# Moving GpSimd's splits and some loads, and adding unread TensorE products in a fused attention and expert block

**Profile.** How to read it: one execution, slowest core, us unless ns; L and a number is a source line. 1 busy time by engine, 2 the same in 40 slices (tenths; PEclk the granted TensorE clock), 3 DMA queues, 4 the chain that set the end, 5 groups by cost and what they waited for, 6 DMA issues and landing times.

```text
span 157.2 us, 2773 instructions
## 1 busy us (share of the span) xinstructions
PE 111.9 (71%) x904; PEld 81.2 (52%) x904; DVE 98.7 (63%) x405; ACT 82.7 (53%) x241; POOL 28.3 (18%) x37
## 2 busy tenths in 40 slices
PE   0510699368679749509001999899999999999993
PEld 0500565246568648407001866467666766777672
DVE  0387626797905488886979868858959617522041
ACT  4025134364856686965492759681765354455330
POOL 8530031024280004000040301303140010000000
PEclk9999999965555675855855559999999999999999
DMA  4920069399600470000000000000000000200001
GB/s 127 332 92 1 0 199 304 69 153 215 231 8 4 142 128 0 0 0 6 0 0 0 0 0 4 0 0 4 0 0 0 0 2 0 71 0 0 0 0 67
DMA packets 8893, 8.50 MB, mean 54 GB/s; under 512 B 2064, under 2 KB 7184, under 8 KB 8880
## 3 DMA queue, kind: packets, MB, share of 16 engines
q1 hardware_dynamic: 8448, 7.75, 19.1%
q10 hardware_dynamic: 432, 0.58, 1.3%
HBM read 7.73 MB, written 0.59 MB: 53 GB/s over the span
## 4 chain that ended last, share of the span: by engine, by line
PE 46%; DVE 26%; ACT 16%; issue 5%; DMA 3%; POOL 2%; SPq 0%; DVEq 0%; POOLq 0%
PE bank L1472 13%; PE bank L1333 5%; PE bank L1455 4%; PE bank L1456 4%; PE bank L1457 4%; DMA xin<-x 3%; PE bank L1380 3%; ACT qk L1028 3%; PE bank L1365 2%; PE bank L1485 2%; DVE qkv L545 2%; PE bank L1288 2%; PE bank L1296 2%; ACT probT L1087 1%; DVE heads L466 1%
## 5 line engine op out<-in xcount | busy, mean ns | idle before, releaser
L1455 PE MATMUL bank<-x3hi,whi 128*128 128x512 f32 (+1 forms) x40 | 25.3, 633 | 1.2 <-ACT prob L1087 0.7
L1087 ACT ACTIVATE probT<-bank,col 128x512 f32<-128x512 f32 (+1 forms) x24 | 15.2, 640 | 13.4 <-PE bank L1457 13.3
L1472 PE MATMUL bank<-probT,wdn 128*128 128x512 f32 (+1 forms) x40 | 18.0, 543 | 0.0
L1456 PE MATMUL bank<-x3hi,wlo 128*128 128x512 f32 (+1 forms) x40 | 15.3, 384 | 0.0
L1457 PE MATMUL bank<-x3lo,whi 128*128 128x512 f32 (+1 forms) x40 | 15.3, 381 | 0.0
L1472 PE MATMUL bank<-prob,wdn 128*128 128x512 f32 (+1 forms) x32 | 14.1, 527 | 0.4 <-issue 0.4
L748 DVE SCALAR_TENSOR_TENSOR qexp<-bank,col,wrow 128x512 f32<-128x512 f32 (+1 forms) x8 | 5.3, 664 | 12.7 <-PE bank L1472 12.7
L1455 PEld LDWEIGHTS bank<-x3hi,whi 128*128 128x128 f32 x40 | 8.0, 201 | 8.7 <-issue 6.5
L1087 ACT ACTIVATE prob<-bank,col 128x512 f32<-128x512 f32 (+1 forms) x16 | 9.7, 618 | 5.0 <-PE bank L1457 5.0
L1028 ACT ACTIVATE qk<-qkv 128x128 f32<-128x128 f32 x32 | 9.4, 297 | 5.0 <-DVE qkv L545 5.0
L1246 POOL CAST whi<-wraw 128x512 fp32r<-128x512 f32 x5 | 3.1, 611 | 45.0 <-issue 30.9
(11 more groups left out here) (211 smaller groups left out, 262.4 us busy)
## 6 DMA issues: line engine op xcount, KB each, us to landing
wraw<-w_up SPq DMA_DIRECT2D x5, 256.0 KB, 3.9
wdn<-w_down SPq DMA_DIRECT2D x5, 256.0 KB, 7.9
gain<-gain_dram SPq DMA_DIRECT2D x4, 256.0 KB, 6.2
qexp<-gain_dram SPq DMA_DIRECT2D x4, 256.0 KB, 6.3
wf<-w_f SPq DMA_DIRECT2D x1, 514.0 KB, 6.2
xin<-x SPq DMA_DIRECT2D x2, 256.0 KB, 4.3
xres<-x SPq DMA_DIRECT2D x8, 64.0 KB, 4.5
out<-qexp SPq DMA_DIRECT2D x4, 128.0 KB, 1.7
```

The source lines that it names most:

```text
L1087: act(hT[k % 2][:, g, c, live(e)], bk(g, UP_BANKS[n])[:, live(e)], ACT.Gelu_apprx_tanh, bias=col[:, K_EB1 + e * FC + c:K_EB1 + e * FC + c ...
L1455: mm(z, hi[:, c * P:(c + 1) * P], xhi, start=True, stop=False)
L1456: mm(z, lo[:, c * P:(c + 1) * P], xhi, start=False, stop=False)
L1472: last = mm(y[:, live(e)], wdn[e][:, c, :], hT[k % 2][:, g, c, live(e)], start=c == 0, stop=c == FC - 1)
```

**Timings so far.**

| what | value |
|---|---|
| median of 3 runs | 159.87 us (159.39 to 160.28) |
| profiled execution, its own time | 159.03 us |
| span of its profile | 157.2 us |
| TensorE busy | 111.9 us (71%) |
| VectorE / ScalarE / GpSimd busy | 98.7 / 82.7 / 28.3 us |
| chain that ended last | PE 46%, DVE 26%, ACT 16%, issue 5%, DMA 3%, POOL 2% |

**Reference program.**

```python
ada = t_emb @ w_ada + b_ada
sh_msa, sc_msa, g_msa, sh_mlp, sc_mlp, g_mlp = jnp.split(ada, 6, axis=-1)
xn = layer_norm(logmap0(x))
xm = expmap0(xn * (1 + sc_msa) + sh_msa)
q = _to_heads(plin(xm, w_q, b_q))   # k, v likewise; plin = expmap0(logmap0(x) @ w + b)
scores = einsum('bhqd,bhkd->bhqk', qt, kt) / sqrt(HD)      # qt = logmap0(q), ...
out_h = expmap0(einsum('bhqk,bhkd->bhqd', softmax(scores), vt))
attn_out = plin(_from_heads(out_h), w_o, b_o)
x = mobius_add(residual, expmap0(g_msa * logmap0(attn_out)))
xn = layer_norm(logmap0(x)); xm = expmap0(xn * (1 + sc_mlp) + sh_mlp)
ff = plin(plin(xm, w_f1, b_f1), w_f2, b_f2)
x1 = x_in + mobius_add(x, expmap0(g_mlp * logmap0(ff)))
# second step, c = x1: gates w_be from the top 2 of 4, mask per expert
out = sum(w_be[:, e] * mask[e] * (gelu(c @ ew1[e] + eb1[e]) @ ew2[e] + eb2[e]) for e in range(4))
y = x1 + out + gelu(c @ sw1 + sb1) @ sw2 + sb2
```

**Patch.** SyncE issues all expert up loads, then the weights and the residual copy of x, without the wait in between; the 16 `xsq` transfers come after the loads of the down weights. GpSimd's first split waits until the first group's projections have been read; the split of the shared expert (4) moves behind both `place_v`; the splits of experts 1 and 2 come one after the other once the first group's head norms are summed; the last stays where it was. TensorE gets a new function `spin`, which multiplies the `ada` weights with themselves into bank 3 of a group; nothing reads the product. It runs 10 times behind `ada`, 3 times behind the first transposes, and 6 times ahead of each group's query transposes, the last two after the bank has been read.

```diff
@@ SyncE
             load_rows(R_BO, R_END)
-            load_up(0)
-            sp.wait_ge(ln_vals[0], nth(LN_VALS, "mean"))
-            for t in range(TG):
-                for b in range(BT):
-                    sp.dma_start(xsq[t * S:(t + 1) * S, b, :], st[b * S:(b + 1) * S, 0, 1, t::TG],
-                                 allow_slow_non_contiguous=True).then_inc(s["xsq_in"], 16)
-            for e in SEQ[0][1:]:
+            for e in SEQ[0]:
                 load_up(e)
...
             for e in SEQ[0]:
                 load_down(e)
+            sp.wait_ge(ln_vals[0], nth(LN_VALS, "mean"))
+            for t in range(TG):
+                for b in range(BT):
+                    sp.dma_start(xsq[t * S:(t + 1) * S, b, :], st[b * S:(b + 1) * S, 0, 1, t::TG],
+                                 allow_slow_non_contiguous=True).then_inc(s["xsq_in"], 16)
@@ GpSimd
             start()
+            p.wait_ge(s["qkv_ready"][0], TG)
             split_up(0)
-            split_up(4)
             place_v(0)
             place_v(1)
+            split_up(4)
+            p.wait_ge(s["vals"][0], nth(VALS[0], "tok"))
             split_up(1)
-            p.wait_ge(s["sq_done"][0], 2 * TG)
             split_up(2)
             p.wait_ge(s["sq_done"][0], 4 * TG)
             split_up(3)
@@ TensorE
+            def spin(g, count):
+
+                for _ in range(count):
+                    mm(bk(g, 3)[:, 0:2 * P], wada[:, 0:P], wada[:, 0:2 * P], start=True, stop=True)
+
             ada()
+            spin(0, 10)
             xn_transposed(0)
             xn_transposed(1)
+            spin(0, 3)
             norm_rows(0)
             project_first(0)
             project_last(0)
             project_first(1)
             norm_rows(1)
+            pe.wait_ge(s["qkv_ready"][0], 2)
+            spin(0, 6)
             transpose_q(0)
             project_last(1)
             transpose_k(0)
             scores(0)
+            pe.wait_ge(s["qkv_ready"][1], 2)
+            spin(1, 6)
             transpose_q(1)
```

**Estimate beforehand.** The path runs through every early stage, so TensorE's clock and VectorE's waits were taken to bound it. Terms 1.5 + 2.5 + 2.2 + 2.2 - 0.5, about 8 us off 159.87, gave 152.0 us, between 149.0 and 156.0.

**After the run.** Faster: a run takes 3.5% less time than it did.

The changed kernel takes 154.06 us (median of 4, 152.71 to 154.65) against 159.63 us (median of 4, 158.25 to 160.28): a ratio of 0.9651 (95% interval 0.9554 to 0.9747), 5.6 us less. The profiled execution took 154.59 us, its span is 152.1 us. Where a difference went is read from one trace per kernel; a microsecond between two medians is not resolved.

The account below looks back on a forecast made before the run.

Parts of the forecast that it names:

- Transposes, row sums and projections: Early stage on TensorE: at the raised clock, transposes and row sums lose about 1.5 us, projections about 2.5 us.
- GpSimd out of VectorE's way: GpSimd's subtraction leaves VectorE's start, saving 1.1 us, and another 1.1 us at the second group's head product.
- The second group's attention: Scores, values and transposes on the path from 41 to 53 us: 2 to 2.5 us less if the clock holds.
- The new order of loads: No term in the sum; only said the tiny square loads move later but still land well before 58 us.
- Collisions of the moved splits: New collisions of GpSimd's moved splits may give back 0.5 us of the gain.
- The strongest way to slower: Clock stays at 1.2 GHz, 25 products overrun TensorE's gaps by some 7 us: 165 us; slower given 0.04.

**Why the prediction was right.**

**The outcome and its main cause.** 152.0 us was forecast, in 149 to 156; it was 154.06 us, 5.6 us and 3.5% less than before. The main cause is the early stage: when the first group's query transposes begin, the traces show a lead of 4.57 us, of 5.1 at the end. Two parts make it. TensorE's clock is up earlier: the projections take 4.76 us instead of 7.49, and from the first transposes to the reading of the projections it takes 7.27 us instead of 11.22. And the rows are ready 1.77 us earlier, mostly since GpSimd no longer holds up VectorE there. With the products taken out and all else left, the lead at the query transposes was 2.15 us, so 2.42 us of it are the products', and the kernel took 156.3 us. The products put alone into the kernel before gave 158.11 us. So neither part makes the gain by itself.

That it is the clock shows in the weight loads of the projections: before, they took 317 to 337 ns until 26 us and 190 ns from there on, and the first record of the granted clock, at full speed, begins at 26.15 us; in the changed kernel all take 190 ns, and that record begins at 12.65 us. The Trainium skill, "TensorE: Matmul & The Clock Gate", section "What's actually happening", says that the slow state is the default and activity releases it; the weight loads at 333 ns before and 190 ns after agree.

**Transposes, row sums and projections, 1.5 and 2.5 us: right.** The first eight transposes and the first row sums fell from 3.80 to 2.06 us, the projections by 2.73 us.

**GpSimd out of VectorE's way, 1.1 us at the start and 1.1 us in the second group's head product: half right.** The head product fell from 1.78 to 0.69 us, and over it VectorE's lead grew from 4.59 us (54.00 instead of 58.59) to 5.93 (55.35 instead of 61.28). At the start the rows were ready 1.77 us earlier, but the first transposes began only 0.52 us earlier, since the ten products ran until 15.2 us. With the first split put back at its old place the kernel took 154.35 us, no slower than can be told. The Trainium skill, "SBUF — State Buffer", section "Who interferes with whom", states that a VectorE instruction with two SBUF inputs contends with a GpSimd instruction that reads SBUF, and that the ports they share are an exclusive lock; the 1.78 us beside a subtraction of 1.26 us and the 0.69 us without one agree.

**The second group's attention, 2 to 2.5 us: the term that was mis-sized.** From its query transposes to its end 11.88 us became 10.16, a gain of 1.72 us. The last six products, put ahead of it, ran mostly at 1.2 GHz, took 4.54 us where the gap was 2.30 us, and gave back 0.77 us of lead, so that 0.95 us were left; without them the kernel took the same 154.12 us. The prediction let the clock set this stage. It did before, when the chain of waits stood on TensorE throughout. In the changed kernel three other things do: ScalarE's and VectorE's work, on which the chain stands from 37.69 to 43.93 us; then TensorE's wait for its own instructions, 1.20 us of it on the path (before, 0.94 and 0.17 us); and the granted clock, which falls again at 43.4 us, so that the second group's weighing of v takes 2.57 us instead of 2.47. That these waits are for instructions was shown with half as many products of twice the width: they moved on by 23 and 24 matmuls, to places that the count of instructions gave beforehand (24 in both).

**The new order of loads, counted at nothing: overlooked.** The prediction saw in it only the later tiny transfers, and these did no harm: VectorE reads them at 54.00 us without a wait. With the loads alone put back the kernel took 156.72 us, outside the forecast's range: bulk loads filled the DMA engines up to 41 us, and TensorE stood 4.07 us for instructions instead of 1.04. That the result came out in the range is to that extent luck: the order that avoids this wait was part of the change, but was not counted. The products alone, in the kernel before and with its order of loads, gave only 0.7% (158.11 us) for other reasons: in its trace the waits for instructions are hardly longer (1.08 and 1.48 us against 1.04 and 1.20), but the products ran longer at the low clock, the three behind the first transposes 2.77 us instead of 1.46 and the last six 5.49 instead of 4.54, and the head product again took 1.78 us.

**Collisions of the moved splits, 0.5 us lost: not on the path.** Operations beside the new splits are stretched (the silu product of 0.19 us takes 1.15 us), but in a wait of VectorE's. What was lost instead lies behind the attention: at a low granted clock, whose phases have moved, the first group's output projection takes 2.05 us instead of 1.13, its feed-forward products 3.79 instead of 3.02. Seven more products in two later idle stretches brought the latter to 2.00 us; that kernel took 152.25 us, which is not told apart from the changed one's time.

**The strongest way to slower, 165 us with products at 1.2 GHz that overrun every gap:** it happened in part, at two of the four places. The ten products held the first transposes 1.35 us behind the rows, and the last six cost 0.77 us ahead of the second group's queries.

**What stays open.** Why the clock fell at 33.1 us in the changed kernel's trace and held to 43.0 us in the one with the first split back; the worth of the second and third split's places each, and of the new order of loads without the products, which were not tried alone; why the parts give more together than the sum of each alone; and whether the kernel at 152.25 us is faster than the changed one.

**What to carry to other kernels.**

Work that nobody reads can pay when the engine's clock is low in a stage that the path runs through; size it so that it ends at the low clock before its gap does, for what overruns delays the path (0.77 us here). Look at every idle time called "issue" on TensorE: count instructions between two of them, and keep bulk loads away from the time in which the next instructions must land. Test the parts of a change both ways, alone and taken out: here the products gave 0.7% alone and splits and loads 1.1%, together 3.5%, and putting the loads alone back cost 2.7 us.

**What the runs showed of the hardware that was not expected.**

TensorE's instructions come in transfers of 16,384 bytes, one for about 256 instructions (128 of the small matmuls with their weight loads). In the second group's attention, where 128 of these take 1.3 to 3.9 us, the transfers start 3.5 to 4.8 us apart, so TensorE outruns them and stood 0.2 to 1.8 us; in the kernel before it stood 0.94 us, at a granted clock of 0.50. Behind bulk transfers an instruction transfer came late enough for TensorE to stand 4.07 us with the loads back in their old order, and 7.08 us with fewer and wider products; with a load of 1 MB started later the 7.08 us became 1.58. The Trainium skill, "Runtime: NRT & Kernel Launch", section "Instruction fetch mechanics", has the 16 KiB blocks of 256 instructions and calls the cost of crossing a block mostly hidden; the size agrees, the cost here does not.

Few instructions decide: with three products less behind `ada`, twelve instructions, the waits in the second group's attention moved by 6 matmuls and one of 1.14 us appeared in the first group's scores. The kernel went to 157.12 us although its projections were read at 21.69 us, earlier than the changed kernel's 22.31.
